# TensorE's order within a step of a cross-attention kernel: all key-side work together, behind the products

**Profiler page.** The page is one execution under the profiler, slowest core; times in us unless marked ns, Lnnn a source line. Parts: engine busy times, 40 slices in busy tenths (PEclk is TensorE's granted clock), DMA queues, the critical chain, the costliest instruction groups (busy, mean ns, idle before and its releaser), DMA issues. The chain is left out here.

```text
span 1840.1 us, 41903 instructions
## 1 busy us (share of the span) xinstructions
PE 1615.4 (88%) x17404; PEld 1117.9 (61%) x17404; DVE 1377.3 (75%) x2339; ACT 976.5 (53%) x1721; POOL 1005.6 (55%) x484
## 2 busy tenths in 40 slices
PE   4489999999999999999999999999946388888887
PEld 2256666666666666666666666666624277777766
DVE  6468777877877787877787787778786678877872
ACT  4246666656656666665665666666522244444442
POOL 0437766777776777776677777677774011110110
PEclk9799999999999999999999999999966699999999
DMA  5653344443334444334444333442312000000000
GB/s 172 159 168 96 95 113 116 113 133 96 95 105 117 113 114 121 96 95 115 114 115 130 96 95 103 116 116 69 82 32 69 1 3 4 7 6 7 6 6 12
DMA packets 82221, 157.25 MB, mean 85 GB/s; under 512 B 39504, under 2 KB 47968, under 8 KB 81264
## 3 DMA queue, kind: packets, MB, share of 16 engines
q1 hardware_dynamic: 82032, 154.57, 30.9%
HBM read 67.43 MB, written 8.39 MB: 41 GB/s over the span
## 5 line engine op out<-in xcount | busy, mean ns | idle before, releaser
L519 POOL TENSOR_TENSOR acc<-acc,PR 128x1024 f32<-128x1024 f32 (+1 forms) x352 | 862.0, 2449 | 176.3 <-ACT PR L581 144.1
L581 ACT ACTIVATE PR<-sc 128x512 f32<-128x512 f32 (+1 forms) x832 | 451.2, 597 | 179.8 <-PE sc L818 172.5
L632 DVE TENSOR_REDUCE mx<-ring 128x1 f32<-128x512 f32 x768 | 480.5, 680 | 7.4 <-PE ring L793 7.2
L793 PE MATMUL ring<-KS,QS 96*128 96x512 f16 x768 | 269.6, 384 | 19.6 <-DVE mx L632 17.1
L832 PE MATMUL out_ps<-PR,V 128*32 128x128 f32 x6656 | 277.2, 280 | 4.0 <-issue 3.9
L818 PE MATMUL sc<-QS,KS 128*128 128x128 f16 (+1 forms) x3328 | 256.3, 220 | 27.6 <-DVE QS L655 26.9
L559 ACT ACTIVATE Kh<-ring,bk_c 128x512 f16<-128x512 f32 (+1 forms) x256 | 152.0, 595 | 232.3 <-PE ring L771 232.3
L818 PEld LDWEIGHTS sc<-QS,KS 128*128 128x128 f16 (+1 forms) x3328 | 220.0, 99 | 81.4 <-DVE QS L655 33.4
L627 DVE SCALAR_TENSOR_TENSOR Kl<-ring,bk_c,Kh 128x512 f16<-128x512 f32 (+1 forms) x256 | 159.2, 633 | 115.4 <-ACT Kh L559 113.1
L612 DVE TENSOR_TENSOR cTl<-ctx_w,cTh 128x1024 f16<-128x1024 f32 x120 | 173.9, 1449 | 87.8 <-ACT cTh L541 87.8
L784 PE MATMUL ring<-wvh,cTh 128*128 128x256 f16 (+1 forms) x832 | 228.6, 275 | 1.6 <-DVE Kl L627 1.6
(11 more groups left out here) (177 smaller groups left out, 2054.9 us busy)
## 6 DMA issues: line engine op xcount, KB each, us to landing
ctx_w<-in_ctx_T SPq DMA_DIRECT2D x32, 1601.0 KB, 7.0
KS<-Kh SPq DMA_DIRECT2D x512, 100.1 KB, 2.2
KS<-Kl SPq DMA_DIRECT2D x256, 100.1 KB, 2.2
QS<-q_rows SPq DMA_DIRECT2D x32, 192.0 KB, 3.1
q_rows<-qh SPq DMA_DIRECT2D x16, 256.0 KB, 4.8
xN<-in_x SPq DMA_DIRECT2D x4, 512.0 KB, 5.5
q_rows<-ql SPq DMA_DIRECT2D x8, 256.0 KB, 4.9
out_dram<-res SPq DMA_DIRECT2D x8, 256.0 KB, 2.1
```

Source lines behind the costliest of these rows:

```text
L519: pool.tensor_tensor(a, a, PR[p_buf(b, t)][0:r, :], ALU.add).then_inc(acc_done, 1)
L581: act.activation(PR[p_buf(b, t)][0:m, 512 * (j % 2):512 * (j % 2) + 512], sc[j % SC][0:m, :], ACT.Exp).then_inc(exped, 1)
L632: dve.tensor_reduce(mx[:, p, g:g + 1], bank[:, :], AX.X, ALU.max).then_inc(out_ring["B"], 1)
L793: last = pe.matmul(bank[:, :], QS[q.par][0:96, p, :], KS[q.par][0:96, p, 512 * g:512 * g + 512], start=True, stop=True)
```

**Timings so far.**

| | before |
|---|---|
| median of 3 runs | 1845.89 us |
| the profiled execution, its own time | 1841.85 us |
| its span in the profile | 1840.1 us |
| mean granted TensorE clock | 0.955 |
| TensorE matmuls busy | 1615.4 us (88%) |
| VectorE busy | 1377.3 us (75%) |
| GpSimd busy | 1005.6 us (55%) |
| ScalarE busy | 976.5 us (53%) |

**Computes.**

```python
q = _split_heads(Q @ W_Q + b_Q)
k = _split_heads(K @ W_K + b_K)
v = _split_heads(V @ W_V + b_V)
scores = jnp.einsum('bhqd,bhkd->bhqk', q, k) * inv_sqrt_dk
weights = jax.nn.softmax(scores, axis=-1)
out = jnp.einsum('bhqk,bhkd->bhqd', weights, v)
...
return combined @ W_O + b_O
```

**Change tried.** In each tile TensorE used to issue the scores, half of the tile's key-side uses (rounded up), in tile 0 the totals of the batch before, the products of one tile back, and the other half. After the change it issues the scores, the totals or products, and then all uses. The order of uses among themselves, the other engines and the amount of work stay as they are.

```diff
                         scores(b, t)
                         uses = SLOTS[t] if q is not None else []
-                        first = (len(uses) + 1) // 2
-                        for n in uses[:first]:
-                            key_use(q, r, n)
                         if t == 0 and prev is not None:
                             totals(prev)
                         if t >= 1:
                             products(b, t - 1)
-                        for n in uses[first:]:
+                        for n in uses:
                             key_use(q, r, n)
                     if q is not None:
                         key_use(q, r, len(NUMBERED) - 1)
```

**After the run.** Slower: a run takes 1.7% more time than it did.

| | before | after |
|---|---|---|
| median | 1844.85 us (4 runs, 1840.92 to 1846.12) | 1876.20 us (4 runs, 1874.92 to 1877.18) |
| ratio to before | | 1.0173, 95% interval 1.0156 to 1.0191 |
| span of the profiled execution | 1840.1 us | 1873.9 us |
| from the first scores of batch 0 to the first of batch 31 | 1228.1 us | 1257.8 us |
| one batch, in the steady state | 39.85 us | 40.89 us |

The account below looks back on a forecast made before the run. TensorE was taken to set the attention's pace; 0.65 + 0.5 - 0.35 = 0.8 us in each of some 30 batches, 24 us more, gave 1870 us. The forecast was 1868 us, range 1846 to 1892.

Parts of the forecast that it names:

- The boundary of a batch: From tile 10 to the next batch's scores: late K10 delays QS and those scores, costing 0.65 us once per batch.
- K02, 0.5 us forecast: Tiles 8 and 9: K02 comes later, maxima need the banks behind it, about 0.5 us of new ring waits per batch.
- The hidden ring waits: Attention: maxima matmuls waiting for VectorE get products ahead of them, hiding 0.35 us of the 0.53 us a batch.
- The other side: Attention: VectorE's slack absorbs the delay, no new ring waits, 0.53 us a batch hidden, 1830 us; chance of faster 0.17.

**Why the prediction was right, and where one of its steps was not.**

**What the change cost.** The kernel went from 1844.85 to 1876.20 us because TensorE, which sets the pace of the attention, gained two waits in each batch of about 40 us that outweigh the old ones it lost. The first: K02, the group of keys matmuls at the head of tile 8, now runs behind the products (the values times the softmax weights), and ScalarE can start on it 0.68 us later (2.62 us after the tile's first scores instead of 1.94). ScalarE and VectorE, idle until it is there, empty it and then the maxima behind it later, and TensorE waits in tile 9 for banks of the ring, the four PSUM banks that all key-side work shares: 0.68 us. The second: the totals of the batch before (the sums that normalize its softmax) now stand right behind the first scores, 0.54 us before GpSimd has ended its last addition into them; the values matmuls V0 had filled that time. Tile 0 grew by 0.61 us. Together 1.29 us; tiles 2 and 4 gave 0.32 us back and tile 11 cost 0.05. With the old order in tiles 0, 1 and 8 both costs were gone and the kernel took 1834.82 us, against 1842.77 us for the kernel before in the same series, so these two waits are more than the whole cost.

**The forecast** was 1868 us in a range of 1846 to 1892. Its sum, 0.65 for the boundary of a batch, 0.5 for K02, less 0.35 for waits that the change hides, came to 0.8 us a batch; the trace has 0.61 and 0.68, less 0.32, and with the small rest 1.04.

**The boundary of a batch, 0.65 us forecast.** The size held (0.61), but not the step that it was worked out from, so this part of the sum is luck. It was said that K10, the keys group in tile 10, late by 0.65 us, would pass its delay down VectorE's list to the copy into QS (the negated maxima that the next batch's scores need), and so to those scores; and that the totals, which would meet GpSimd's addition, added nothing to it, since the scores ahead of them came later by as much. This step failed: K10 was 0.68 us late (ScalarE started on it 2.84 us after the tile's first scores instead of 2.16), but tile 12 up to the next batch's scores took 3.16 us before and after. With tile 10 alone changed the kernel took 1845.22 us against 1843.71, where the step wanted about 20 us more; all that was left of K10's delay was 0.05 us in tile 11. Two things stood in its way. VectorE's list has slack at mparts, a small write of the negated maxima: in the kernel before it lasts 1.93 us, since it ends only when GpSimd's addition does. And the last item ahead of the copy, Kl of K13, waits for ScalarE's Kh of K13, which comes behind the exponentials of tile 12 and was not late, though the matmuls of K13 were. Here it is in the kernel before and after:

```profile
828.78 0.32 ACT L559 ACTIVATE Kh<-ring,bk_c 128x65 f16<-128x65 f32 x1
```

```profile
847.21 0.32 ACT L559 ACTIVATE Kh<-ring,bk_c 128x65 f16<-128x65 f32 x1
```

It ends 1.10 us ahead of the next batch's first scores in both (829.10 and 830.20; 847.53 and 848.63). That the profile puts the wait of the first scores down to VectorE's copy says who ended last, not that everything ahead of it in VectorE's list is tight. So the full cost came through the totals: with V0 put back ahead of them tile 0 was at 3.76 us again. The times before the change gave its size: the addition ended at 831.31 and the first scores at 830.82 (830.20 + 0.62), 0.49 us for the totals to wait if the scores come no later; the wait was 0.54 us.

**The totals and the first products go together.** That same kernel, with the old order in tile 0 alone, took 1890.59 us, more than the full change. The totals start VectorE's finish of the old batch, which normalizes its output (2.8 us until its last result), and the first products wait for that finish. The full change moves both earlier: the finish ends 0.27 us ahead of the first products, as it did before the change. So the new wait of the totals is paid for once, and tile 1 stays at 3.75 us. With V0 back, but the values matmuls V2 of tile 1 still behind the products, tile 1 took 4.89 us; with both back, 3.75 us, and the kernel 1858.77 us. This link was not in the forecast; it did not alter its sum, but it would have misled anyone who undoes only the part that shows the wait.

**K02, 0.5 us forecast as an estimate.** Right in mechanism and short in size: 0.68 us. With the old order in tile 8 alone the kernel took 1855.83 us, 20 us less than after the change, while the old order in tile 9, where the wait shows, gave 1875.56 us, nothing. The estimate should have been the whole delay, 0.68 us. That ScalarE and VectorE were idle ahead of K02 does not say so, as they were idle ahead of K10 too. What does is that nothing behind K02 takes the delay up: VectorE goes from it straight into three reductions, in the trace of the kernel after from 836.27 to 838.82 without a pause, and the maxima matmuls B61 and B62 of tile 9 need the banks that the first two of them empty.

**The hidden ring waits, 0.35 us forecast.** Right in mechanism, and near in size. In nearly every batch of the kernel before, the second maxima matmul of tile 4 waited for a bank:

```profile
804.82 0.39 PE L793 MATMUL ring<-KS,QS 96*128 96x512 f16 x1 [0.39 <-DVE mx L632]
```

Now the products stand ahead of it, the wait is gone, and the tile takes 2.69 us instead of 2.99; the other such wait, 0.21 us in tile 5, stayed. The mean of 0.32 us has a part that was not forecast, 0.08 us in tile 2: in three of 27 batches TensorE had waited there before for something that the profile does not name, and what it was stays open.

**The other side** (ring waits hidden, no new ones, 1830 us) needed VectorE to make up the delay from slack. It does so behind K10 but not behind K02, and it can do nothing for the totals. Where just the costly parts are taken out, the kernel takes 1834.82 us, 8 us less than before the change, about half of the 16 us that this side had: 0.25 us a batch and not 0.53.

**What took up K10's delay** is a hold of VectorE by GpSimd. The mparts write (128x8, f32 to f16) in the first batch, with GpSimd idle, and in a batch of the steady state of the kernel before, and between them GpSimd's additions of that batch:

```profile
108.46 0.17 DVE L647 TENSOR_SCALAR mparts<-nmx 128x8 f16<-128x8 f32 x1
...
815.17 12.32 POOL L519 TENSOR_TENSOR acc<-acc,PR 128x1024 f32<-128x1024 f32 x5 [0.69 <-ACT PR L581]
...
825.60 1.93 DVE L647 TENSOR_SCALAR mparts<-nmx 128x8 f16<-128x8 f32 x1
```

The additions end at 827.49 and the write at 827.53. After the change, when VectorE came to it at a later point of the addition, the same write took 0.80 us:

```profile
843.08 2.35 POOL L519 TENSOR_TENSOR acc<-acc,PR 128x1024 f32<-128x1024 f32 x1 [0.35 <-ACT PR L581]
...
844.66 0.80 DVE L647 TENSOR_SCALAR mparts<-nmx 128x8 f16<-128x8 f32 x1
```

It ended at 845.46, the addition at 845.43. With tile 10 alone changed it took 1.27 us and ended 0.04 us after the addition. In each of these three traces 31 of the 32 writes, all but that of the first batch, fall into an addition and end 0.03 us after it. So the end is set by GpSimd, and arriving later costs nothing as long as one arrives before the addition ends. The Trainium skill, "SBUF — State Buffer", section "Who interferes with whom", says that a VectorE instruction in a 2-port mode, which tensor_scalar can enter, and a GpSimd instruction exclude each other for the whole of the one that came first; these traces agree, with GpSimd first each time. That this write was in such a mode is not shown; no run here changed its form.

**What to carry to other kernels.**

When a pacing engine's program order is changed, follow each moved item to the engines that were idle until it came: if the list behind it runs without a pause, the whole delay goes on (K02), while a list with a wait for a third party in it, or whose end hangs on another engine, swallows it (K10). Work placed between a producer on another engine and its reader is cover for the latency (V0 for GpSimd's addition, V2 for VectorE's finish), and such covers can hang together; taking away or putting back one alone can cost more than the whole change. A table of tile-to-tile start times of two traces locates such costs to a few hundredths of a microsecond, as long as one looks at single batches beside the means, and the tile that shows a wait need not be the one whose order causes it.

**What the runs showed of the hardware.**

- A 128x8 write on VectorE (eight elements a partition, f32 to f16) took 0.17 us with GpSimd idle and 1.93, 1.27 or 0.80 us during an f32 addition of GpSimd, according to when it came; each time it ended 0.03 to 0.04 us after the addition, which is less than the 0.17 us that it takes alone. The 2.35 us of the addition itself did not change.
- The wait that the profile names can be the wrong one of several semaphores: 1.07 us put down to ScalarE's copy of V, ended by then for 0.88 us, were a wait for VectorE's combT, whose end came 0.09 us before the matmuls.
